# Masked attention scores kept by VectorE and transposed by TensorE, in the second of four cross-attention layers

**Profile.** One profiled execution on the slowest core, in us unless ns is written; L12 is line 12 of the kernel. 1 busy time (PEld: TensorE's weight loads), 2 busy tenths in 40 slices (PEclk: granted clock), 3 DMA queues, 4 the chain that ended last, 5 costly groups with the idle time before them and its releaser, 6 DMA issues.

```text
span 1328.8 us, 30648 instructions
## 1 busy us (share of the span) xinstructions
PE 1047.9 (79%) x11808; PEld 884.9 (67%) x11808; DVE 789.8 (59%) x2974; ACT 563.0 (42%) x1291; POOL 420.5 (32%) x379
## 2 busy tenths in 40 slices
PE   2366877877789886887888866888988888889886
PEld 1355766766767765665666655677877777778775
DVE  3655555455456655556557654666566666556763
ACT  2043544344443533433334443445445545544542
POOL 1134434343322313213213322333323333442420
PEclk9578989999899988988889988899999999999997
DMA  3587234523343141452253366516525441446871
GB/s 99 114 177 176 65 85 111 128 76 90 68 74 65 49 98 49 77 102 62 47 107 91 85 148 132 120 53 144 130 70 133 97 93 45 105 92 143 188 154 40
DMA packets 117550, 132.29 MB, mean 100 GB/s; under 512 B 15760, under 2 KB 103840, under 8 KB 111648
## 3 DMA queue, kind: packets, MB, share of 16 engines
q1 hardware_dynamic: 81424, 97.90, 33.0%
q10 hardware_dynamic: 35984, 32.44, 10.7%
HBM read 91.76 MB, written 38.54 MB: 98 GB/s over the span
## 4 chain that ended last, share of the span: by engine, by line
PE 57%; DVE 15%; ACT 10%; issue 6%; DMA 6%; ACTq 3%; POOL 3%; SPq 1%; DVEq 0%; POOLq 0%
PE ps_s L704 27%; PE ps_b L880 6%; PE ps_d L901 6%; PE ps_b L883 5%; PE ps_b L875 4%; PE ps_a L853 3%; DMA c_lo<-ct 3%; PE ps_s L718 3%; ACT parts L1013 3%; DVE m_neg L1341 2%; PE ps_d L911 2%; DVE t L1235 2%; ACT t L1029 2%; ACT t L960 2%; ACT L1034 2%
## 5 line engine op out<-in xcount | busy, mean ns | idle before, releaser
L1115 ACT ACTIVATE probs<-ps_b 128x512 f32<-128x512 f32 x384 | 216.7, 597 | 258.3 <-PE ps_b L883 257.4
L880 PE MATMUL ps_b<-stacks 97*128 97x128 bf16 x1536 | 223.6, 231 | 45.9 <-ACT m_rows L1109 45.8
L883 PE MATMUL ps_b<-m_rows,select 128*128 128x128 bf16 x1536 | 221.7, 230 | 0.0
L880 PEld LDWEIGHTS ps_b<-stacks 97*128 97x128 bf16 x1536 | 153.0, 103 | 99.4 <-ACT m_rows L1109 57.1
L1341 DVE TENSOR_REDUCE m_neg<-ps_a 128x4 f32<-128x512 f32 (+1 forms) x256 | 164.2, 683 | 43.6 <-PE ps_a L853 43.6
L1470 POOL TENSOR_TENSOR parts<-t,parts 128x512 bf16<-128x512 f32 x72 | 81.7, 1134 | 296.8 <-DVE parts L1245 296.8
L883 PEld LDWEIGHTS ps_b<-m_rows,select 128*128 128x128 bf16 x1536 | 159.2, 104 | 0.2
L901 PE MATMUL ps_d<-probs,values 128*32 128x128 f32 x3072 | 131.3, 292 | 0.0
L853 PE MATMUL ps_a<-stacks 97*128 97x128 bf16 (+1 forms) x1280 | 119.6, 233 | 5.1 <-DMA stacks<-key_bias 4.5
L1322 DVE CUSTOM_DVE_ANT_0 c_tok<-ps_a,mask_tok 128x128 bf16<-128x128 f32 x512 | 112.6, 285 | 0.0
L1109 ACT ACTIVATE m_rows<-ps_d 128x128 bf16<-128x128 bf16 x192 | 53.0, 276 | 131.9 <-PE ps_d L862 105.3
(11 more groups left out here) (176 smaller groups left out, 2734.7 us busy)
## 6 DMA issues: line engine op xcount, KB each, us to landing
q_parts<-parts SPq DMA_DIRECT2D x32, 384.0 KB, 2.8
k_parts<-parts SPq DMA_DIRECT2D x32, 384.0 KB, 2.8
stacks<-q_parts SPq DMA_DIRECT2D x32, 384.0 KB
stacks<-k_parts SPq DMA_DIRECT2D x96, 128.0 KB
stacks<-k_parts SPq DMA_DIRECT2D x32, 384.0 KB
stacks<-q_parts SPq DMA_DIRECT2D x32, 256.0 KB
x_in<-x_after ACTq DMA_DIRECT2D x24, 256.0 KB, 8.7
x_tok<-x_after ACTq DMA_DIRECT2D x24, 256.0 KB, 5.8
```

Of the source, the lines that this page charges most:

```text
L880: nc.tensor.matmul(to, k_stack(i)[0:ROWS, k, (h0 + u) // layer.group, cut], q_stack(i)[0:ROWS, h0 + u, cut], start=not layer.float_mask, s ...
L883: last = nc.tensor.matmul(to, select[:, u, :], m_rows[:, n % 2, :], start=False, stop=True, skip_group_check=layer.float_mask)
L1115: nc.scalar.activation(probs[:, (2 * n + f) % 4, :], ps_b[f][:], ACT.Exp).then_inc(*b_out.rise((n, f)))
```

**Timings so far.**

| | before |
|---|---|
| median of 3 runs (lowest to highest) | 1323.05 us (1320.27 to 1333.71) |
| profiled execution: own time / span | 1330.59 / 1328.8 us |
| busy: TensorE, its weight load | 1047.9 us (79%), 884.9 us (67%) |
| busy: VectorE, ScalarE, GpSimd | 789.8 (59%), 563.0 (42%), 420.5 us (32%) |
| mean granted TensorE clock | 0.922 |
| chain that ended last | PE 57%, DVE 15%, ACT 10%, issue 6%, DMA 6% |

**Computes.**

```python
q = (x @ Wq + bq)                   # 32 heads x 8
k, v = ctx @ Wk + bk, ctx @ Wv + bv # 8 heads x 8
scores = einsum('bkgld,bksd->bkgls', q, k) / sqrt(8)
scores = scores + mask[:, :, None, :, :]          # float mask
attn = softmax(scores, axis=-1)
out = einsum('bkgls,bksd->bkgld', attn, v) @ Wo + bo
x = layer_norm(out + x) * gamma + beta
```

**Change tried.** In L1 VectorE now stores the masked scores in f32 (`z_half`) while it takes the maxima; GpSimd subtracts the maxima from the first half of a unit, ScalarE forms the maxima less the scores of the second half (and its exponential takes the scale -1); TensorE transposes the eight 128x128 blocks into `ps_b`. The second scores, the two mask products, the split of the mask and the transpose and copy of the maxima are gone there. The buffers of even units lie in a part of `stacks` that L1 leaves free, those of odd units in `c_tok` and a new tile. Other layers keep their path.

```diff
+        def z_half(n, f):
+            if n % 2:
+                return z_odd[:] if f else flat(c_tok[:])
+            return f32(stacks[units[n][0] % 2][:, (40 + 4 * f) * GT:(44 + 4 * f) * GT])
...
                 def scores_less_maxima(n):          # TensorE
...
-                        if layer.float_mask:
-                            for j, m in enumerate((mask_hi[s], mask_lo[s])):
-                                nc.tensor.matmul(d[:], m[:, b, :], repeat(ident_r[:], 4), start=j == 0, stop=False,
-                                                 skip_group_check=True)
...
+                def turn_scores(n):
+                    for f in range(2):
+                        if n >= 1:
+                            pe.wait_ge(b_out.sem, b_out.at((n - 1, f)))
+                        pe.wait_ge(z_less[f].sem, z_less[f].at(n))
+                        for j in range(4):
+                            last = nc.tensor.transpose(ps_b[f][:, j * T:(j + 1) * T],
+                                                       z_half(n, f)[:, j * T:(j + 1) * T], ident[:])
+                        last.then_inc(*b_full.rise((n, f)))
...
                 for n in range(N + 2):
-                    if n < N:
+                    if n < N and not is_masked(n):
                         turn_maxima(n)
...
-                        scores_less_maxima(n)
+                        if is_masked(n):
+                            turn_scores(n)
+                        else:
+                            scores_less_maxima(n)
...
+                def maxima_less_scores(n):          # ScalarE
+                    act.wait_ge(a_out.sem, a_out.at((n, 1)))
+                    for j in range(4):
+                        z = z_half(n, 1)[:, j * T:(j + 1) * T]
+                        last = nc.scalar.activation(z, z, ACT.Identity, scale=-1.0, bias=m_neg[:, n % 2, 4 + j:5 + j])
+                    last.then_inc(*z_less[1].rise(n))
...
-                            nc.scalar.activation(probs[:, (2 * n + f) % 4, :], ps_b[f][:], ACT.Exp).then_inc(
+                            nc.scalar.activation(probs[:, (2 * n + f) % 4, :], ps_b[f][:], ACT.Exp,
+                                                 scale=-1.0 if is_masked(n) and f else 1.0).then_inc(
...
                         nc.scalar.activation(o_t[:, (n - 1) % 2, 0:width], att_bank(("PV", n - 1))[:, 0:width],
                                              ACT.Copy).then_inc(*pv_out.rise(n - 1))
+                    if is_masked(n + 1):
+                        maxima_less_scores(n + 1)
...
                     if layer.float_mask:            # maxima(n), VectorE
-                        dve.wait_ge(a_full.sem, a_full.at((n, 1)))
-                        nc.vector.tensor_copy(spare[:], minus_half[:, 0:1])
-                        junk = c_tok[:].rearrange("p a b -> p (a b)").bitcast(BF16)
-                        for u in range(U):
-                            last = nc.vector.tensor_tensor_reduce(
-                                out=junk[:, u * T:(u + 1) * T], in0=ps_a[u // 4][:, u % 4 * T:(u % 4 + 1) * T],
...
-                        nc.vector.tensor_scalar(m_parts[:, p, 0:U], m_neg[:, p, 0:U], -1.0, None, ALU.mult).then_inc(
...
-                        nc.vector.scalar_tensor_tensor(
-                            out=m_parts[:, p, 8:8 + U], in0=m_neg[:, p, 0:U], scalar=-1.0, in1=m_parts[:, p, 0:U],
-                            op0=ALU.mult, op1=ALU.subtract).then_inc(*m_ready.rise(n))
+                        if n == first_unit[i]:
+                            dve.wait_ge(mask_clamped.sem, mask_clamped.at(i))
+                        if is_masked(n - 2):
+                            dve.wait_ge(b_full.sem, b_full.at((n - 2, 1)))
+                        for f in range(2):
+                            dve.wait_ge(a_full.sem, a_full.at((n, f)))
+                            nc.vector.tensor_copy(spare[:, f:f + 1], minus_half[:, 0:1])
+                            for j in range(4):
+                                u = 4 * f + j
+                                last = nc.vector.tensor_tensor_reduce(
+                                    out=z_half(n, f)[:, j * T:(j + 1) * T], in0=ps_a[f][:, j * T:(j + 1) * T],
+                                    in1=mask_tok[i % 2][:, b, :], scale=1.0, scalar=-LARGEST, op0=ALU.add,
+                                    op1=ALU.max, accum_out=m_neg[:, p, u:u + 1])
...
+                            last.then_inc(*a_out.rise((n, f)))
...
+                def scores_less_maxima(n):          # GpSimd
+                    pool.wait_ge(a_out.sem, a_out.at((n, 0)))
+                    z = z_half(n, 0).rearrange("p (h k) -> p h k", h=4)
+                    nc.gpsimd.tensor_tensor(out=z, in0=z, in1=m_neg[:, n % 2, 0:4].unsqueeze(2).broadcast_to(
+                        [128, 4, T]), op=ALU.subtract).then_inc(*z_less[0].rise(n))
...
                     for h in range(2):
+                        if h == 0 and is_masked(n + 1):
+                            scores_less_maxima(n + 1)
                         for key in beside[n, h]:
                             side_step(key)
```

More of the change, by code:

```diff
@@ L221, in xattn_program @@
         mask_tok = [sb(f"mask_tok{s}", [128, G, T]) for s in range(2)]
-        MASK_COL = DT * (2 * D + 2 * LAYERS[1].kc)
-        mask_hi, mask_lo = ([t[:, MASK_COL + s * GT:MASK_COL + (s + 1) * GT].rearrange("p (b k) -> p b k", b=G)
-                             for s in range(2)] for t in w_small)
+        z_odd = sb("z_odd", [128, 512])
         x_tok = [sb(f"x_tok{s}", [128, G, D]) for s in range(2)]
@@ L245, in xattn_program @@
         minus_half = sb("minus_half", [128, G])
-        spare = sb("spare", [128, 1])
+        spare = sb("spare", [128, 2])
         act_spare = sb("act_spare", [128, 2])
         ident = sb("ident", [128, 128])
-        ident_r = sb("ident_r", [128, 128], F32R)
         ident_b = sb("ident_b", [128, 128], BF16)
@@ L299, in xattn_program, with is_masked @@
         temp_of = {key: n for n, key in enumerate(temps)}
+        def is_masked(n):
+            return 0 <= n < N and layer_of(units[n][0]).float_mask
         att_uses = []
         for n in range(N + 2):
-            att_uses += [("MT", n)] if n < N else []
+            att_uses += [("MT", n)] if n < N and not is_masked(n) else []
             att_uses += [("OT", n - 2)] if n >= 2 else []
@@ L347, in xattn_program @@
         const_ready = signal("const_ready")
-        const_ready.plan(["eye_b", "eye_r", "select", "mask_f", "count", "bias0", "bias1", "inverse", "ok", "factors"])
+        const_ready.plan(["eye_b", "select", "mask_f", "count", "bias0", "bias1", "inverse", "ok", "factors"])
         cleared = signal("cleared")
@@ L383, in xattn_program @@
         mask_clamped = signal("mask_clamped")
-        mask_hi_ready = signal("mask_hi_ready")
-        mask_lo_ready = signal("mask_lo_ready")
+        z_less = [signal(f"z_less{f}") for f in range(2)]
+        bias_cleared = signal("bias_cleared")
         s_full = signal("s_full")
@@ L426, in xattn_program @@
             mask_loaded[i % 2].plan([i])
-        for g in (mask_clamped, mask_hi_ready, mask_lo_ready, gamma_done, y_scaled):
+        for g in (mask_clamped, gamma_done, y_scaled):
             g.plan(masked)
+        for g in z_less:
+            g.plan([n for n in range(N) if is_masked(n)])
+        bias_cleared.plan(range(2))
         x_loaded.plan(range(ITERS))
@@ L447, in xattn_program @@
             g.plan(halves)
-        for g in (m_ready, mt_full, mt_out, pv_full, pv_out, ot_full, ot_out):
+        for g in (m_ready, mt_full, mt_out):
+            g.plan([n for n in range(N) if not is_masked(n)])
+        for g in (pv_full, pv_out, ot_full, ot_out):
             g.plan(range(N))
@@ L844, in scores_for_maxima @@
                         pe.wait_ge(k_stacked[s].sem, k_stacked[s].at(last_key_load(i)))
-                        if layer.float_mask:
-                            pe.wait_ge(mask_lo_ready.sem, mask_lo_ready.at(i))
+                        if i - GROUPS in masked and i < 2 * GROUPS + 2:
+                            pe.wait_ge(bias_cleared.sem, bias_cleared.at(s))
                         if i < 2:
@@ L866, in scores_less_maxima @@
                     i, b, h0 = units[n]
-                    layer, s, cut = layer_of(i), i % 2, slice(b * T, b * T + T)
+                    layer, cut = layer_of(i), slice(b * T, b * T + T)
                     pe.wait_ge(mt_out.sem, mt_out.at(n))
@@ L880, in scores_less_maxima @@
                             nc.tensor.matmul(to, k_stack(i)[0:ROWS, k, (h0 + u) // layer.group, cut],
[L881 to L884, removed]
+                                             q_stack(i)[0:ROWS, h0 + u, cut], start=True, stop=False)
+                            last = nc.tensor.matmul(to, select[:, u, :], m_rows[:, n % 2, :], start=False, stop=True)
+                        last.then_inc(*b_full.rise((n, f)))
[7 more added lines that the diff above has]
```

(26 more changed lines are left out.)

**After the run.** The edit saved 3.2% of the run time.

The median is 1283.23 us (4 runs, 1278.46 to 1291.37) against 1325.34 us before: ratio 0.9683, 95% interval [0.9606, 0.9759], 42 us faster.

What follows compares the result with a forecast made beforehand. TensorE was taken to set the pace of the second layer's 64 units; 74 us relieved less 27 given back (ScalarE's chain, lower clock) leaves 47 us, so 1276 us, range 1252 to 1302 us.

Steps and rivals of the forecast that it cites:

- The relieved work, 74 us: Second layer's 64 units: mask, score and maximum products go, eight transposes come; TensorE relieved of about 1.15 us a unit, 74 us.
- Eight transposes, forecast at 0.88 us: Added to TensorE in each second-layer unit: eight f32 transposes, 0.88 us, from four of that shape taking 0.44 us.
- The wait for the maxima: TensorE's idle wait for the transposed maxima, 22.1 us in 300 us, goes; other waits take part of its place.
- 15 us for ScalarE's chain: In units without projections ScalarE's exponentials, output copy and four passes near 3 us against TensorE's 2.3; 15 us given back.
- other waits: Other waits of the same second-layer units will take part of the place of the maxima's wait; no size given.
- 10 to 15 us for the clock: Second layer's stage: another 10 to 15 us given back to a lower TensorE clock in the new gaps.
- The way to a slower kernel, a clock near 0.70: Gaps and transposes pull the stage's granted clock near 0.70: 416 us in place of 392, kernel 1347; slower by over 1% 0.05.
- The 291 us of work at full clock: TensorE's remaining work in the second layer's stage, about 291 us at full clock, taking 416 us at a clock near 0.70.

**Why the prediction was right, and where its sum was not.**

The forecast was 1276 us (1252 to 1302), from 74 us less TensorE work, 15 us given back to ScalarE's chain and 12 to the clock. Measured were 1283.23 us, 42 us less than before. The main cause: TensorE sets the pace of the second layer's stage and has 69.4 us less to do there (327.1 to 257.7 us busy); 19.4 us of that came back as new idle time (61.4 to 80.8 us), which leaves the 50 us by which the stage is shorter in the two traces. Part of it is had without the relieved work: the chain of the maxima taken out alone made the kernel 26 us faster.

- **The relieved work, 74 us: right.** Where neither kernel waits for the two round trips, the low half of the turned heads and the load of the projected context, the same change takes 75.5 us off TensorE's busy time and 68.3 us off the kernel. Eight transposes, forecast at 0.88 us, took 0.87 us where TensorE ran without a break at a granted clock of 1.00, 1.07 us between 459.85 and 460.91 us, and 1.71 us at a granted clock of 0.50. The Trainium skill, page "TensorE: Matmul & The Clock Gate", section "Part 4: PE-mode transpose", gives about 275 ns for one 128x128 bf16 transpose within a kernel. The f32 ones of this trace agree with it, with a median of 273 ns, and in the 0.87 us they follow each other every 0.11 us.
- **The wait for the maxima counted as nothing net: nearly so in the sum of waits, but too coarse.** The prediction let the wait go (22.1 us in 300) and had others take part of its place, with no figure in the sum. In the stage 37.0 us of waits in the chain of the maxima went, and 29.9 us of waits for VectorE's maxima and ScalarE's passes came. The chain taken out alone, with all second scores and mask products kept, made the kernel 26 us faster (0.979 of before). Two products a half unit put back into the kernel after cost 20 to 23 us and left 19 to 22 us of the gain. So work and chain each bring part, and they overlap: after the chain is gone, another 52 us less TensorE time brought only 16 us, while new waits for ScalarE's passes (16.9 us) and VectorE's maxima (10.1 us more) came.
- **15 us for ScalarE's chain: too much for what it was.** The four passes were even longer than forecast (0.39 us each, 1.17 to 1.29 us for four, against 1.1), and TensorE waited 16.9 us for them. Yet with the passes cut away the kernel took 1279.92 us, not told apart from 1283.23: the waits moved in part to the low half of the turned heads (18.9 to 21.0 us) and the load of the context (12.6 to 18.3 us, the third layer's part of either included), and the stage was 6.3 us shorter in the trace. GpSimd's subtraction cut from 128x512 to 128x4 changed nothing (1283.59 us).
- **What took the time instead: two round trips of the neighbouring groups,** for which the prediction had only "other waits" and no figure. In the second layer TensorE's waits for the low half that GpSimd makes behind other work rose from 9.0 to 18.9 us, and those for the load of the projected context from none to 5.9 us. With both taken away the kernel after took 1245.90 us, 37 to 40 us less, while the same edit gave the kernel before 16 to 18 us. The difference, 21 to 26 us by the medians and the ratios and give or take some 12, is what the shorter units no longer cover; in the traces it is 20.5 us (the stage is 70.5 us shorter without the round trips, 50 with them).
- **10 to 15 us for the clock: about right.** The granted clock of the stage went from 0.92 to 0.89. With the round trips away TensorE's same work took 10.6 us less, at 0.93. So the lower clock went with the new gaps; the transposes, the same 512 in both, do not bring it by themselves.
- **The way to a slower kernel, a clock near 0.70, did not come:** in the stage it was 0.89, and between 500 and 550 us 0.86, as before. The 291 us of work at full clock in that sum were too many, as if the stage had no idle time: what was left is about 229 us at full clock (an estimate, 257.7 us at 0.89).

So the time came out as forecast in part by luck. What came in place of the chain of the maxima, put at a loss of 15 us for ScalarE's passes, left 7 us less waiting than before (29.9 us for VectorE's maxima and ScalarE's passes, after 37.0 us), and the round trips, put at nothing, took 21 us or more, the clock's part among them. The two errors nearly cancel.

What stays open: how much of the 21 to 26 us belongs to each of the two round trips, which were only taken away together (by the waits, most of it to the low half of the turned heads); and whether ScalarE's passes would cost more with the round trips away, which was not run. The load of the context is not a slower one: from issue to landing it took 7.3 us in the median and up to 14.5 before, 8.0 and up to 14.4 after, but TensorE now comes to it sooner. Why it takes so long to land is not shown.

**What to carry to other kernels.**

When the engine that sets the pace gets less to do, look up what its work has been covering: every round trip through other engines, and every load, that ends with little slack, such as the two for which TensorE waited 9.0 us in this layer before and 24.8 after. Taking away one wait that the list shows (ScalarE's 16.9 us) brought 3 to 8 us, not told apart from none, because the next ones ended just behind it; so price waits by where they would move, not by their own length. And a row of the list can hold more than one layer's waits: go by the tiles before you put it down to one. And undo the parts of a change one at a time: here the smaller edit, dropping the chain of the maxima, alone gave 26 of the 42 us.

**What the runs showed of the hardware that was not expected.**

- A ScalarE pass of 128x128 f32 from SBUF to SBUF with a bias per partition took 391 ns, longer than its 128x128 bf16 copy out of PSUM (276 ns), though four in a row took 1.17 to 1.29 us, which is 0.29 to 0.30 us for each that follows another. The forecast had taken the copy's time for it. The Trainium skill, page "ScalarE: Activation LUTs", section "What ACT_TABLE_LOAD costs", gives about 280 ns and 0.833 ns an element for a pass with such a bias, and about 93 ns of overlap between passes in a row; worked out from that page a pass of 128 is an estimated 387 ns and one in a row 294 ns, and the trace agrees, with 391 ns and 0.29 to 0.30 us.
- Behind a wait of 4.03 us TensorE's granted clock was 0.50, and 12 products that took 1.46 us at a granted clock of 1.00 took 2.93 us: this wait cost another 1.47 us in the work right behind it.
- VectorE's combined add and maximum took 285 ns for 128x128 whether it wrote bf16 (before) or f32 (after).
- GpSimd's 128x512 subtraction with a broadcast operand took 1.04 us, less than the 1.27 us of its low halves of the same size.
